# A two-layer model in one kernel: input in four pieces, norms placed in the mixtures' blocks, another end

## What was changed

The input is loaded in four pieces of 512 tokens, each with its own semaphore, ahead of the four constants; the first block waits for none of them. The first norm waits for each piece where it uses it, and for the constants on SyncE. The norms ahead of both mixtures are now made inside the mixture phase: with the mixture's buffers and semaphores, with no clear of their own, with the router's weights and the first two experts' loads issued by SyncE and the first two splits made by GpSimd in the norm's block. The zeroing of X moves from the first block into the first norm's block. At the end only the residual sums are made, and M is stored in four pieces, each when its four sums are done.

```diff
@@ -52,7 +52,7 @@
 
 
 def layer_norm_block(nc, res, src, dst, add_shifted=None, room=None, owner=None, loads=None, setup=None,
-                     after_squares=None, after_scale=None, tables=None, finish=None):
+                     after_squares=None, after_scale=None, tables=None, finish=None, ready=None):
 
 
 
@@ -81,6 +81,8 @@
                 def mean(c):
                     if add_shifted is not None:
                         pe.wait_ge(added, 4 * (c + 1))
+                    if ready is not None:
+                        ready(pe, c)
                     nc.tensor.matmul(bank[c][:, :], avg[:, :], src[:, cols(c)], start=True, stop=True).then_inc(mean_done, 1)
 
                 def variance(c):
@@ -105,6 +107,8 @@
 
                 def deviation(c):
                     dve.wait_ge(mean_done, c + 1)
+                    if ready is not None:
+                        ready(dve, c)
                     nc.vector.tensor_tensor(dev[:, cols(c)], src[:, cols(c)], bank[c][:, :], ALU.subtract).then_inc(dev_done, 1)
 
                 def scaled(c):
@@ -191,7 +195,7 @@
     return pieces
 
 
-def moe_phase(nc, res, d, M, XN):
+def moe_phase(nc, res, d, M, XN, ready=None, more_loads=None, more_setup=None):
 
     bank, ident = res["bank"], res["ident"]
     with ExitStack() as ctx:
@@ -239,32 +243,52 @@
         def cols(c):
             return slice(c * CH, (c + 1) * CH)
 
+        def load(sp, e):
+            k = e % 2
+            if e >= 2:
+                sp.wait_ge(wld, e - 1)
+            sp.dma_start(w1[:, k, :], d["moe_w1"][e, :, :]).then_inc(w1ld[k], 16)
+            if e >= 2:
+                sp.wait_ge(down, (e - 1) * TILES)
+            sp.dma_start(w2[:, k, :], d["moe_w2"][e, :, :]).then_inc(w2ld[k], 16)
+            sp.dma_start(b1[:, k, :], d["moe_b1"][e, :, :]).then_inc(w2ld[k], 16)
+
+        def split(pool, e):
+            k = e % 2
+            pool.wait_ge(w1ld[k], e // 2 * 16 + 16)
+            if e >= 2:
+                pool.wait_ge(up, (e - 1) * TILES)
+            nc.gpsimd.tensor_copy(w1h[:, k, :], w1[:, k, :]).then_inc(whd, 1)
+            pool.wait_ge(whd, e + 1)
+            nc.gpsimd.tensor_tensor(w1l[:, k, :], w1[:, k, :], w1h[:, k, :].bitcast(FP32), ALU.subtract).then_inc(wld, 1)
+
+        def first_loads(sp):
+            sp.dma_start(wr[:, :], d["moe_wr"]).then_inc(ldr, 16)
+            sp.dma_start(b2[:, :], d["moe_b2"]).then_inc(ldr, 16)
+            load(sp, 0)
+            load(sp, 1)
+            if more_loads is not None:
+                more_loads(sp)
+
+        def first_splits(pool):
+            if more_setup is not None:
+                more_setup(pool)
+            split(pool, 0)
+            split(pool, 1)
+
+        layer_norm_block(nc, res, M, plain(XN), owner=(ctx, sems), loads=first_loads, setup=first_splits, ready=ready,
+                         room=(H[:, 0, :], H[:, 1, :], acc[:, :, :].rearrange("p t n -> p (t n)")))
+
         with nc.Block() as block:
             @block.sync
             def _(sp):
-                sp.dma_start(wr[:, :], d["moe_wr"]).then_inc(ldr, 16)
-                sp.dma_start(b2[:, :], d["moe_b2"]).then_inc(ldr, 16)
-                for e in range(EXPERTS):
-                    k = e % 2
-                    if e >= 2:
-                        sp.wait_ge(wld, e - 1)
-                    sp.dma_start(w1[:, k, :], d["moe_w1"][e, :, :]).then_inc(w1ld[k], 16)
-                    if e >= 2:
-                        sp.wait_ge(down, (e - 1) * TILES)
-                    sp.dma_start(w2[:, k, :], d["moe_w2"][e, :, :]).then_inc(w2ld[k], 16)
-                    sp.dma_start(b1[:, k, :], d["moe_b1"][e, :, :]).then_inc(w2ld[k], 16)
+                for e in range(2, EXPERTS):
+                    load(sp, e)
 
             @block.gpsimd
             def _(pool):
-                for e in range(EXPERTS):
-                    k = e % 2
-                    pool.wait_ge(w1ld[k], e // 2 * 16 + 16)
-                    if e >= 2:
-                        pool.wait_ge(up, (e - 1) * TILES)
-                    nc.gpsimd.tensor_copy(w1h[:, k, :], w1[:, k, :]).then_inc(whd, 1)
-                    pool.wait_ge(whd, e + 1)
-                    nc.gpsimd.tensor_tensor(w1l[:, k, :], w1[:, k, :], w1h[:, k, :].bitcast(FP32),
-                                            ALU.subtract).then_inc(wld, 1)
+                for e in range(2, EXPERTS):
+                    split(pool, e)
 
             @block.tensor
             def _(pe):
@@ -1809,17 +1833,19 @@
         mask = sb("mask", [P, 4, 2 * WIN])
         start_ld = ctx.enter_context(nc.semaphore("start_ld"))
         out_st = ctx.enter_context(nc.semaphore("out_st"))
+        last_add = ctx.enter_context(nc.semaphore("last_add"))
+        x_ld = [ctx.enter_context(nc.semaphore(f"x_ld{c}")) for c in range(NC)]
         res = dict(ps=ps, bank=bank, ident=ident, avg=avg, eps=eps, ln1024=ln1024, tiny=tiny, rank=rank, rot=rot,
                    mask=mask, phase=0)
 
         with nc.Block() as block:
             @block.sync
             def _(sp):
-                for dst, src in ((M[:, :], d["x"]), (ident[:, :], d["c_ident"]), (rot[:, :], d["c_rot"]),
-                                 (mask[:, :, :].rearrange("p g k -> p (g k)"), d["c_mask"]),
-                                 (rank[:, :, :].rearrange("p t e -> p (t e)"), d["c_rank"])):
+                for c in range(NC):
+                    sp.dma_start(M[:, c * CH:(c + 1) * CH], d["x"][:, c * CH:(c + 1) * CH]).then_inc(x_ld[c], 16)
+                for dst, src in ((rank[:, :, :].rearrange("p t e -> p (t e)"), d["c_rank"]), (ident[:, :], d["c_ident"]),
+                                 (rot[:, :], d["c_rot"]), (mask[:, :, :].rearrange("p g k -> p (g k)"), d["c_mask"])):
                     sp.dma_start(dst, src).then_inc(start_ld, 16)
-                sp.wait_ge(start_ld, 16 * 5)
 
             @block.gpsimd
             def _(pool):
@@ -1827,26 +1853,38 @@
                 nc.gpsimd.memset(eps[:, :], EPS)
                 nc.gpsimd.memset(tiny[:, :], 1e-24)
                 nc.gpsimd.memset(ln1024[:, :], float(10.0 * np.log(2.0)))
-                nc.gpsimd.memset(X[:, :], 0.0)
-
-            @block.vector
-            def _(dve):
-                dve.wait_ge(start_ld, 16 * 5)
-
-        layer_norm_block(nc, res, M, plain(XN))
-        moe_phase(nc, res, d, M, XN)
+
+        def take_input(eng, c):
+            eng.wait_ge(x_ld[c], 16)
+
+        def take_constants(sp):
+            sp.wait_ge(start_ld, 16 * 4)
+
+        def clear_stream(pool):
+            nc.gpsimd.memset(X[:, :], 0.0)
+
+        moe_phase(nc, res, d, M, XN, take_input, take_constants, clear_stream)
         recurrence_phase(nc, res, d, M, XN)
-        layer_norm_block(nc, res, M, plain(XN))
         moe_phase(nc, res, d, M, XN)
         local_transformer_phase(nc, res, d, M, X)
         fire_attention_phase(nc, res, d, M, XN, X)
         local_transformer_phase(nc, res, d, M, X)
-        layer_norm_block(nc, res, M, plain(XN), add_shifted=X)
         with nc.Block() as block:
+            @block.vector
+            def _(dve):
+                for b in range(B):
+                    for lo, sh in ((0, 0), (64, 1)):
+                        m = M[lo:lo + 64, b * T:(b + 1) * T]
+                        x = X[lo:lo + 64, b * XS + sh:b * XS + sh + T]
+                        nc.vector.scalar_tensor_tensor(out=m, in0=x, scalar=0.5, in1=m,
+                                                       op0=ALU.mult, op1=ALU.add).then_inc(last_add, 1)
+
             @block.sync
             def _(sp):
-                sp.dma_start(out, M[:, :]).then_inc(out_st, 16)
-                sp.wait_ge(out_st, 16)
+                for c in range(NC):
+                    sp.wait_ge(last_add, 4 * (c + 1))
+                    sp.dma_start(out[:, c * CH:(c + 1) * CH], M[:, c * CH:(c + 1) * CH]).then_inc(out_st, 16)
+                sp.wait_ge(out_st, 16 * NC)
 
 
 def rotary_constants():
```

## What the kernel has to compute

```python
x = x + 0.5 * moe(layernorm(x))                 # 8 experts, the best 2 by softmax, FFN 512, exact GELU
x = x + recurrence(layernorm(x))                # gated linear recurrence over the tokens
x = x + 0.5 * moe(layernorm(x))                 # same weights as the first
x = x + 0.5 * local_transformer(layernorm(x))   # 6 layers of windowed attention and a gated FFN
x = x + fire_attention(layernorm(x))            # 16 heads, a learned bias by distance
x = x + 0.5 * local_transformer(layernorm(x))   # same weights as the first
```

## The kernel as it stood

| what | value |
|---|---|
| time, median of 3 runs | 4067.25 us |
| time of the profiled execution | 4065.2 us |
| its span in the profile | 4063.4 us |
| PE, ACT, DVE, POOL busy | 92%, 80%, 78%, 64% of the span |
| granted TensorE clock, mean | 0.97 of full speed |
| a load of 256 KB of a mixture's weights (x32), issue to landing | 2.9 us, median |

### One profiled run, no edit

The page is one execution under the profiler, slowest core; times in us unless marked ns, Lnnn a source line. Parts: engine busy times, 40 slices in busy tenths (PEclk is TensorE's granted clock), DMA queues, the critical chain, the costliest instruction groups (busy, mean ns, idle before and its releaser), DMA issues. The chain is left out here.

```text
span 4063.4 us, 167180 instructions
## 1 busy us (share of the span) xinstructions
PE 3725.1 (92%) x66080; PEld 2910.6 (72%) x66080; DVE 3158.2 (78%) x6474; ACT 3267.2 (80%) x10760; POOL 2616.4 (64%) x2490
## 2 busy tenths in 40 slices
PE   8969979999999999999986978999999999999996
PEld 7948957777777777777774547777777777777773
DVE  2242268988888888888875879888888889888883
ACT  4434459999999999999983768999999999999994
POOL 0010047777877778777862658787777877778771
PEclk9979989999999999999997989999999999999997
DMA  1000024333333333333420013333333333333331
GB/s 40 19 1 25 18 75 123 100 107 119 106 117 106 105 120 96 111 119 104 122 86 8 1 36 112 115 109 118 99 111 115 110 115 102 107 116 106 117 107 32
DMA packets 547030, 361.35 MB, mean 89 GB/s; under 512 B 32321, under 2 KB 532817, under 8 KB 546001
## 3 DMA queue, kind: packets, MB, share of 16 engines
q1 hardware_dynamic: 546256, 350.66, 28.7%
HBM read 248.59 MB, written 101.97 MB: 86 GB/s over the span
## 5 line engine op out<-in xcount | busy, mean ns | idle before, releaser
L1341 POOL TENSOR_TENSOR lt_t<-lt_t,lt_rn 128x512 f32<-128x512 f32 x768 | 786.2, 1045 | 664.6 <-DVE lt_rn L1195 662.7
L1071 ACT ACTIVATE lt_pb<-lt_pb,lt_mx 128x64 f32<-128x64 f32 x3072 | 1022.5, 342 | 0.0
L1335 POOL TENSOR_TENSOR lt_t<-lt_t 128x512 f32<-128x512 f32 x768 | 972.0, 1288 | 2.6 <-DVE lt_t L1169 2.6
L49 PE MATMUL ps<-lt_wh,lt_xh 128*128 128x512 f32 (+1 forms) x1536 | 577.7, 376 | 44.1 <-DVE lt_t L1169 26.0
L1071 ACT ACTIVATION_READ_ACCUMULATOR lt_pb<-lt_pb,lt_mx 128x1 f32 x3072 | 598.8, 195 | 0.0
L1051 ACT ACTIVATE lt_qkT<-ps 128x512 f32<-128x512 f32 x768 | 459.4, 598 | 129.7 <-PE ps L871 129.2
L1180 DVE TENSOR_REDUCE lt_ss<-lt_sq 128x8 f32<-128x512 f32 x768 | 520.3, 677 | 41.7 <-ACT lt_sq L1046 36.0
L1169 DVE TENSOR_TENSOR lt_t<-ps,lt_tab 128x512 f32<-128x512 f32 x768 | 526.0, 685 | 4.0 <-issue 1.1
L1175 DVE TENSOR_TENSOR lt_t<-ps,lt_tab 128x512 f32<-128x512 f32 x768 | 522.4, 680 | 1.6 <-PE ps L871 0.3
L50 PE MATMUL ps<-lt_wl,lt_xh 128*128 128x512 f32 (+1 forms) x1536 | 519.4, 338 | 1.4 <-issue 1.4
L51 PE MATMUL ps<-lt_wh,lt_xl 128*128 128x512 f32 (+1 forms) x1536 | 520.5, 339 | 0.0
(11 more groups left out here) (230 smaller groups left out, 7468.0 us busy)
## 6 DMA issues: line engine op xcount, KB each, us to landing
lt_vw<-v_scratch SPq DMA_DIRECT2D x768, 256.0 KB, 3.7
v_scratch<-lt_vv SPq DMA_DIRECT2D x384, 256.0 KB, 2.1
lt_wraw<-in_lt_wqkv SPq DMA_DIRECT2D x56, 384.0 KB, 6.2
moe_w<-in_moe_w SPq DMA_DIRECT2D x32, 256.0 KB, 2.9
lt_wo<-in_lt_wo SPq DMA_DIRECT2D x48, 128.0 KB, 4.0
lt_w<-in_lt_w SPq DMA_DIRECT2D x12, 341.0 KB, 4.4
lt_w<-in_lt_w SPq DMA_DIRECT2D x12, 192.0 KB, 4.0
lt_gl<-in_lt_qs SPq DMA_DIRECT2D x2, 768.0 KB, 5.7
```

The costliest lines, as they stand in the source:

```text
L49: nc.tensor.matmul(out, lh, rh, start=start, stop=False)
L1071: ins = nc.scalar.activation(p, p, ACT.Exp, bias=mx[:, par, c:c + 1], accum_out=sm[:, par, c:c + 1])
L1335: nc.gpsimd.tensor_tensor(o, o, t2[:, t, :], ALU.add).then_inc(padd[t], 1)
L1341: nc.gpsimd.tensor_tensor(o, o, rn[:, u[1] % 2, 8 * t:8 * t + 8].unsqueeze(2).to_broadcast([P, 8, DH]), ALU.mult).then_inc(qkd[t], 1)
```

## Forecast, written ahead of the run

TensorE's waits at three seams were taken as what could be saved, the long phases unchanged: start 2.6, two mixtures 4.4 and end 10.2 us sum to 17.2 us, giving 4050 us, with 4043 to 4054 us for 8 times in 10.

## Timing with the edit

New time over old: 0.9964, so close to no change.

| | kernel before | changed kernel |
|---|---|---|
| time, median of 8 runs each | 4068.69 us (4065.52 to 4072.12) | 4053.02 us (4041.17 to 4060.37) |
| ratio | | 0.9964, 95% interval 0.9953 to 0.9975 |
| time of the profiled execution | 4065.2 us | 4057.16 us |
| its span; granted clock | 4063.4 us; 0.970 | 4055.2 us; 0.966 |

The ratio stands for 14.6 us off (10 to 19). The single executions of the changed kernel lie 19 us apart, more than that gain, and the profiled one is among the longer ones. So the two traces are compared stretch by stretch first, and their spans last.

The account below looks back on a forecast made before the run.

Parts of the forecast that it names:

- The start: First block, waiting for whole input and all constants: without that wait the norm starts near 5.2 us, gain 2.6 us.
- Each mixture: Router's matmuls begin with the block, its load issued in the norm's block: 1.9 us; clear left out: perhaps 0.3 us net.
- The end: After the last transformer: sixteen sums, then a last store piece of 256 KB; end near 4053.2 us, gain 10.2 us.
- keep their work: Long transformer phases, nearly the whole span, stay as they are; the change acts only on three seams where TensorE waits.
- a sum of gaps: The change's worth is what the seams at start, two mixtures and end save: 17.2 us in all.
- Full clock for the router through a shorter gap: Router and first products, at granted clock 0.50 before: TensorE staying at full clock saves up to 5 us more per mixture.
- The splits on GpSimd beside the norm: In the norm's block, GpSimd's splits may slow VectorE by a few us.
- The way to a slower kernel: Moved seams leave TensorE at half clock over 40 us longer per mixture, losing 20 us each; near 4090 us; slower: 0.01.

## Afterwards

### Why the prediction came out as it did

The main cause of the gain is the end: the norm after the last transformer, whose result nobody used, stood between the last sums and the store. Without it, and with the store in four pieces, the time from the first sum to the end of the span fell from 20.4 to 10.0 us. With the new end alone the kernel took 4055.5 us against 4066.9 us before (ratio 0.9976, 9.8 us off). The start and the two joined norms alone, with the old end, gave 4061.0 us (ratio 0.9989, 4.5 us off). Together that is 14.3 us; the whole change gave 14.6 us, from 4068.7 to 4053.0 us in the median.

The prediction was 4050 us with a range of 4043 to 4054 us. The median of 4053.0 us lies inside, but five of the eight single executions lie outside, the profiled one at 4057.2 us among them.

- The start, forecast as 2.6 us by no longer waiting for the constants: 2.9 us (first mean at 4.88 us instead of 7.80 us). Held.
- Each mixture, forecast as 1.9 us by loading the router's weights in the norm's block and 0.3 us by leaving out the norm's clear, 4.4 us for both. The mechanism held: the wait of 1.86 us is gone, and the clear gave 0.74 us at the norm and cost 0.5 us at the mixture's end. The size is no fixed number. In the profiled execution the two mixtures gave 4.6 us in all (7.5 us ahead at the second mixture's first tile down, less 2.9 us of the start). The first gave only 1.3 us of that, since its norm and its router's matmuls ran longer at half clock, 13.4 and 6.97 us, where with the old end put back they took 12.4 and 5.84 us. In three of four traces with this front (the late one less the 7.0 us of its late start) the lead at that tile was 10.3 us, 3.3 us more than the 7.0 us forecast for start and mixtures together. Yet over all runs the start and the joined norms alone gave 4.5 us (1 to 8).
- The end, forecast as 10.2 us and "hardly in doubt": 10.4 us from the first sum to the end of the span. Held. The store put back in one piece costs 1.5 us, so the norm is worth 8.9 us of it.
- The step that failed is the first one: that the long transformer phases "keep their work", so that the change is worth "a sum of gaps" and nothing has to be put down for the rest. The work was kept and its duration was not. The three gaps gave 17.9 us in the profiled execution, a little more than the 17.2 us forecast, and its span fell by 8.2 us only: the part between the second mixture and the last products took 9.9 us more. In the stretches where it was lost TensorE alone was busy longer, at a granted clock of 0.56 instead of 0.77 over the seam ahead of the attention. Most of this is no cost of the change. With the old start and norms and only the end changed, the same part again took 9.9 us more in its profiled execution; with the changed kernel started 7 us late it took 3.5 us less. Whether a few us of it are a cost of the new start and joined norms stays open: the four kernels that have them (the changed one, the one with the old end put back, the one with one store, the late one) came out 3 to 7 us short, over all runs, of what their traces save outside that part, and the kernel with the new end alone 0.5 us short, but with an interval of 4 to 15 us off around its 9.8.
- A sum that came from one trace of before had to carry such a spread in its range. Above the point the range left 4 us, and the executions of the changed kernel alone lie 19 us apart. That the median came within 3 us of the point is in part luck: the gaps paid more in most traces than was forecast, and the rest of the program took back more than that.
- Full clock for the router through a shorter gap, named as a possible gain of up to 5 us per mixture: it came in part, in some executions. In the first mixture the 32 matmuls took 7.00 us before, 6.97 us in the changed kernel's trace, and 5.84 and 5.13 us in the traces with the old end put back and with one store.
- The splits on GpSimd beside the norm, named as a loss of a few us by a slower VectorE: the slowing is there and its cost is small. One product of VectorE took 1.73 us beside GpSimd's subtraction instead of 0.69 us, and the second mixture's norm became 0.4 us longer.
- The way to a slower kernel, over 40 us more at half clock in each mixture, did not happen.

That TensorE's clock falls where its work has gaps fits what the Trainium skill says in "TensorE: Matmul & The Clock Gate", section "What's actually happening": "the default state is throttled, and activity releases the throttle." The traces agree where there is a clock to read: 0.98 to 1.00 where TensorE is busy throughout, 0.56 to 0.81 in the stretches with gaps. The same section calls the window over which activity is watched free-running, so that the point of the switch differs between runs of one kernel. The runs agree that the clock differs from run to run, and with it the length of the part between the second mixture and the last products, by 13.4 us over six traces; what decides it in a given run was not tried.

The rule of the Trainium skill's page "DMA: Bandwidth & Descriptors", section "Rules for kernel authors", to issue a DMA early and to wait on its semaphore late, is what the joined blocks do with the router's weights. The trace agrees: the wait of 1.86 us at the first mixture and 1.82 us at the second is gone.

### What to carry to other kernels

First ask of each block at a seam whether anyone reads its result: the unused norm, with 8.9 us, was the largest single item here. A transfer whose first reader stands behind a block's opening belongs in the block before. Where a program has gaps in TensorE's work, at its seams or within a phase, take the spread of single runs into the range of a forecast, and compare traces between common instructions, not by their spans. And hold what the traces save against the runs of each edit alone: the two need not agree, as with the start and the joined norms here.

### What the runs showed of the hardware

- Program text between two instructions, 3.7 ms long and the same but for 0.5 us of clears, took from 3696.6 to 3710.0 us. Over three stretches of it, the kernel before and the one with the new end alone differ by 4.0 us at a clock of 0.73 for 0.81, by 0.0 us at 1.00, and by 3.7 us at 0.63 for 0.77, with equal busy times of VectorE, ScalarE and GpSimd to within 1 us.
- The spread reaches single runs: 4041.17 to 4060.37 us in eight runs of the changed kernel, 4056.95 to 4072.27 us in 19 runs of the kernel before. Medians of a few runs of two such kernels can stand the wrong way round: the kernel with one store, whose end is 1.5 us longer, had a median 6 us lower.
- Seven semaphores more to clear at a mixture's end lengthened TensorE's idle time there from 3.14 to 3.65 us (first mixture) and from 2.78 to 3.28 us (second), the same in all four traces that have them to within 0.01 us. A block of their own had cost 0.74 us at the norm.
- A product of VectorE (128x512, fp32) took 1.73 us while GpSimd subtracted beside it, and 0.69 us otherwise; in two other traces the same product took 1.52 us. In the four traces with the splits beside the second mixture's norm, that norm's last average came 0.2 to 0.4 us later after its first mean.
